# A gated cross-attention and mixture-of-experts kernel: two buffers of raw weights, another order of the attention stage, and one GpSimd chain for three context scales

### Which function is being tuned?

```python
x = x + tanh(g_xattn) * xattn(layernorm(x), ctx, ctx)       # x: 16 x 224 x 512, ctx: 16 x 750 x 512
x = x + tanh(g_ffn) * ffn(layernorm(x), gate_w, w1, w2, w3)

def xattn(x, w1, w2):                        # for each of the 16 batches
    h = einsum('eth,efh->etf', x, w1)
    return einsum('etf,efh->eth', gelu(h), w2)

def ffn(x, gate_w, w1, w2, w3):              # 8 experts, top 2, hidden size 256
    scores = softmax(xf @ gate_w)
    top_scores, top_idx = top_k(scores, 2)
    xs = scale.T[:, :, None] * xf[None]      # scale: the top scores, zero elsewhere
    h = silu(xs @ w1) * (xs @ w3)
    return (h @ w2).sum(axis=0)
```

### What does the change do?

The raw weights get two buffers, loaded two matrices ahead; all matrices pass the same three helpers (the step's own matrix, and one that begins in an odd step and ends in the next). The loops over batches are written out on every engine. GpSimd makes the three scales of a batch's context in one chain of four instructions on three columns, after the third sum. The squares of the context are written over a low half of the context that is free by then, and no longer into a buffer of their own. In the first step the rows are normalised and transposed before the context, through a second PSUM bank. VectorE's routing steps use one broadcast instruction where they had two or four, take the positions one step later, and find the top two ahead of the low half of the rows. A block of 24 products on the identity in every odd step is gone.

```diff
-        w_raw = sb("w_raw", [P, KD * HID])
+        w_raw = [sb(f"w_raw{u}", [P, KD * HID]) for u in range(2)]
...
+        def batches(eng, body):
+            for i in range(B - 1):
                 body(i, i % 2, i // 2)
-            pairs = (B - tail - PEEL) // 2
-            with eng.Fori(0, pairs) as it:
-                if seq:
-                    total, seq.base, seq.n = seq.base + seq.n, it * steps + (seq.base + seq.n), 0
-                body(it * 2 + PEEL, PEEL % 2, it + PEEL // 2)
-                body(it * 2 + (PEEL + 1), (PEEL + 1) % 2, it + (PEEL + 1) // 2)
-                if seq:
-                    assert seq.n == steps, seq.n
...
-            src = ctx_raw[:, AHEAD:AHEAD + 2, :].rearrange("p a d -> p (a d)") if isinstance(n, int) and n == 3 * E - 1 else w_raw[:, :]
-            return src.rearrange("p (k n) -> p k n", k=(KD, KD, KH)[kind])
+            return w_raw[n % 2][:, :].rearrange("p (k n) -> p k n", k=(KD, KD, KH)[kind])
+        def matrix(n):
+            return n, (n - 1) % 3 if n else 2, (n - 1) // 3 if n else E - 1
...
-        def second_matrix(body, i, u, h):
+        def own_matrix(body, i, u, h):
+            body(*matrix(3 * h + u))
+        def split_begin(body, i, u, h):
             if u:
-                body(h * 3 + 2, 1, h)
-        def late_matrix(body, i, u, h):
-            if not u and later(i, 2):
-                body(h * 3 - 1, 1, h - 1)
+                body(*matrix(3 * h + 2))
+        def split_end(body, i, u, h):
+            if not u and i >= 2:
+                body(*matrix(3 * h - 1))
...
-                if later(n, 1):
-                    sp.wait_ge(w_split, n)
+                if later(n, 2):
+                    sp.wait_ge(w_split, n - 1)
                 src, rows, k = ((w1, D, KD), (w3, D, KD), (w2, HID, KH))[kind]
-                sp.dma_start(w_raw[:, :].rearrange("p (k n) -> p k n", k=k), src[bass.ds(e * rows, rows), :].rearrange("(k p) n -> p k n", p=P)).then_inc(w_loaded, 16)
+                sp.dma_start(raw(n, kind), src[bass.ds(e * rows, rows), :].rearrange("(k p) n -> p k n", p=P)).then_inc(w_loaded[n % 2], 16)
...
-            first_matrix(load_weight, 0, 0, 0)
+            for n in range(2):
+                load_weight(*matrix(n))
...
-                if not u and later(i, 1):
-                    first_matrix(load_weight, i, u, h)
...
-                second_matrix(load_weight, i, u, h)
-                if not u:
-                    first_matrix(load_weight, i + 1, 1 - u, h)
+                for n in ((3 * h + 3,) if u else (3 * h + 1, 3 * h + 2)):
+                    if n >= 2:
+                        load_weight(*matrix(n))
...
-            def scale_from(gmax, inv, s, bits=0):
+            def scale_from(gmax, inv, s, bits=0, n=1):
+                exp, exp_i = exp_f[:, 0, 0:n], exp_f[:, 1, 0:n].bitcast(I32)
                 seq.done(g.tensor_scalar(exp_i, gmax.bitcast(I32), 0.5 ** (MANT + 1), None, ALU.mult))
                 seq.hold()
-                seq.done(g.tensor_scalar(exp_f[:, 0:1], exp_i, float(ROOT), float(1 << MANT), ALU.add, ALU.mult))
+                seq.done(g.tensor_scalar(exp, exp_i, float(ROOT), float(1 << MANT), ALU.add, ALU.mult))
                 seq.hold()
-                seq.done(g.tensor_scalar(inv, exp_f[:, 0:1], float((TOP - 1 + bits) << MANT), None, ALU.subtract))
-                return g.tensor_scalar(s, exp_f[:, 0:1], -1.0, float((2 * BIAS + TOP - 1 + bits) << MANT), ALU.mult, ALU.add)
+                seq.done(g.tensor_scalar(inv, exp, float((TOP - 1 + bits) << MANT), None, ALU.subtract))
+                return g.tensor_scalar(s, exp, -1.0, float((2 * BIAS + TOP - 1 + bits) << MANT), ALU.mult, ALU.add)
...
+            def all_rows_scale(i, u):
+                hold(pool, ctx_sum_ready, i * NQ + NQ)
+                scale_from(ctx_sum[:, :], ctx_inv[u][:, :], ctx_s[u][:, :], 0, NQ).then_inc(ctx_scaled, NQ)
...
-                if two:
-                    rows_scale(i + 2, u, 0)
-                    rows_scale(i + 2, u, 1)
                 if later(i, 2):
                     exps(i - 2)
                 if two:
-                    rows_scale(i + 2, u, 2)
-            batches(pool, step, seq, POOL_STEPS)
+                    all_rows_scale(i + 2, u)
...
-                a.activation(squares[0:CR, :].rearrange("p (c d) -> p c d", c=2), ctx_raw[0:CR, 2 * q:2 * q + 2, :], ACT.Square,
+                if later(i, 2):
+                    act.wait_ge(attn_part, (i - 2) * NQ + q + 1)
+                a.activation(ctx_part[i % 2][1][:, 2 * q:2 * q + 2, :], ctx_raw[0:CR, 2 * q:2 * q + 2, :], ACT.Square,
...
             ctx_squares(0, 0)
             ctx_high_part(0, 0, 0)
             ctx_squares(0, 1)
+            xnT_high(0, 0, 0)
+            xnT_high(1, 0, 1, L_ps)
             ctx_squares(0, 2)
             ctxT_out(0, 0, 0)
-            xnT_high(0, 0, 0)
             ctxT_out(0, 0, 1)
+            ctx_tot_out(0)
             ctx_high_part(0, 0, 1)
-            xnT_high(1, 0, 1)
-            ctx_tot_out(0)
             ctx_high_part(0, 0, 2)
...
+                    ctx_high_part(1, 1, 0)
+                    gelu(0, 0, 1)
                     ctx_squares(1, 2)
+                    ctx_tot_out(1)
+                    ctx_high_part(1, 1, 1)
                     act.wait_ge(table_ready, 48)
-                ctx_tot_out(i + 1)
-                late_matrix(late_tot_out, i, u, h)
-                ctx_high_part(i + 1, w, 0)
-                late_matrix(weight_high, i, u, h)
-                ctx_high_part(i + 1, w, 1)
-                gelu(i, u, 1)
+                else:
+                    ctx_tot_out(i + 1)
+                    ctx_high_part(i + 1, w, 0)
+                    ctx_high_part(i + 1, w, 1)
+                    gelu(i, u, 1)
+                split_end(weight_tot_out, i, u, h)
                 ctx_high_part(i + 1, w, 2)
+                own_matrix(weight_squares, i, u, h)
+                split_end(weight_high, i, u, h)
                 ctxT_out(i + 1, w, 0)
                 ctxT_out(i + 1, w, 1)
-                if u:
-                    first_matrix(weight_squares, i, u, h)
+                own_matrix(weight_tot_out, i, u, h)
+                gelu(i, u, 2)
                 if later(i, 1):
                     xfT_out(i * 4, 0)
-                gelu(i, u, 2)
+                own_matrix(weight_high, i, u, h)
+                split_begin(weight_squares, i, u, h)
                 if later(i, 1):
                     xfT_out(i * 4 + 1, 1)
-                if u:
-                    first_matrix(weight_tot_out, i, u, h)
                 ctxT_out(i + 1, w, 2)
                 xnT_high(i * 4 + 2, w, 0)
-                if not u:
-                    first_matrix(weight_squares, i, u, h)
                 ctxT_out(i + 1, w, 3)
-                if u:
-                    first_matrix(weight_high, i, u, h)
                 if two:
                     ctx_squares(i + 2, 0)
                 xnT_high(i * 4 + 3, w, 1)
                 if two:
                     ctx_squares(i + 2, 1)
-                if not u:
-                    first_matrix(weight_tot_out, i, u, h)
                 ctxT_out(i + 1, w, 4)
                 if two:
                     ctx_squares(i + 2, 2)
                 ctxT_out(i + 1, w, 5)
-                if not u:
-                    first_matrix(weight_high, i, u, h)
-                second_matrix(weight_squares, i, u, h)
...
-                for t in range(2):
-                    ins = v.tensor_scalar(dl[:, t, :], mx[:, t, :], mx[:, t, 0:1], None, ALU.subtract)
-                    if t == 0:
-                        seq.done(ins)
-                ins.then_inc(dl_ready, 1)
+                v.tensor_tensor(dl[:, :, :], mx[:, :, :], mx[:, :, 0:1].to_broadcast([TT, 2, E]), ALU.subtract).then_inc(dl_ready, 1)
-                for t in range(2):
-                    for k in range(TOPK):
-                        seq.done(v.tensor_scalar(oh[:, t, k, :], iota_e[:, :], ixf[:, t, k:k + 1], None, ALU.is_equal))
+                seq.done(v.tensor_tensor(oh[:, :, :, :].rearrange("p t k e -> p (t k) e"), iota_e[:, :].rearrange("p (o e) -> p o e", o=1).to_broadcast([TT, 2 * TOPK, E]),
+                                         ixf[:, :, :].rearrange("p t (k o) -> p (t k) o", o=1).to_broadcast([TT, 2 * TOPK, E]), ALU.is_equal))
...
+            norm1(0, 0)
             context_low(0, 0, 0)
-            norm1(0, 0)
             xnT_low(0, 0, 0, 0)
+            xnT_low(0, 1, 0, 1, L_ps)
             context_low(0, 0, 1)
-            xnT_low(0, 1, 0, 1)
             context_low(0, 0, 2)
             dve.wait_ge(tanh_ready, 1)
...
                 j, w = i - 1, 1 - u
                 if later(i, 1):
                     residual(j, w)
-                if not u and later(i, 1):
+                if later(i, 3):
+                    route_pos(i - 3, w, (i - 3) // 2)
+                if later(i, 1):
                     stats2(j)
                 a_low(i, u, 0)
```

(156 more changed lines are left out.)

57 lines of the change are left out of this document (16 added, 41 removed).

### What did one profiled run look like?

The page is one execution under the profiler, slowest core; times in us unless marked ns, Lnnn a source line. Parts: engine busy times, 40 slices in busy tenths (PEclk is TensorE's granted clock), DMA queues, the critical chain, the costliest instruction groups (busy, mean ns, idle before and its releaser), DMA issues.

```text
span 768.5 us, 17661 instructions
## 1 busy us (share of the span) xinstructions
PE 670.2 (87%) x4806; PEld 463.5 (60%) x4807; DVE 439.6 (57%) x1399; ACT 464.6 (60%) x771; POOL 418.1 (54%) x571
## 2 busy tenths in 40 slices
PE   1698987998988889889879889998999999999991
PEld 1676775787766767668768635554555555555550
DVE  3348676777787578788777855445333333333330
ACT  6688886687877768877877533443444444444441
POOL 4323356456565554755665257676555655555552
PEclk9899999999999999999999989999999999999997
DMA  7416745444464354366351346566666666666563
GB/s 195 110 53 183 205 119 139 133 140 115 131 179 102 105 179 125 107 164 195 114 145 52 104 96 124 93 110 106 117 111 111 111 112 111 118 110 115 106 122 56
DMA packets 51362, 94.53 MB, mean 123 GB/s; under 512 B 17024, under 2 KB 25344, under 8 KB 51312
## 3 DMA queue, kind: packets, MB, share of 16 engines
q1 hardware_dynamic: 34096, 60.02, 28.0%
q0 software_dynamic: 16400, 33.89, 24.5%
q10 hardware_dynamic: 816, 0.02, 0.1%
HBM read 61.89 MB, written 32.01 MB: 122 GB/s over the span
## 4 chain that ended last, share of the span: by engine, by line
PE 33%; issue 14%; DMA 13%; DVE 11%; POOL 6%; ACT 5%; DVEq 1%; POOLq 1%; another core or an unknown queue 1%; ACTq 0%; SPq 0%
PE bank L1416 12%; DMA out_rows<-ctx_raw,meta 8%; PE bank L1425 6%; PE bank L1270 4%; PE bank L1258 3%; DMA ctx_raw<-xf_rows,meta 3%; DMA w_raw<-in_L_ffn_w 3%; PE bank L1394 2%; PE bank L1244 2%; ACT squares L609 1%; POOL exp_f L466 1%; DVE w L984 1%; PE bank L1405 1%; POOL ctx_max L479 1%; PE bank L1216 1%
## 5 line engine op out<-in xcount | busy, mean ns | idle before, releaser
L1416 PE MATMUL bank<-w,ctxT 128*128 x756 | 174.8, 381 | 0.9 <-DVE ctxT L1169 0.9
L555 POOL DMA_INDIRECT out_rows<-ctx_raw,meta x63 | 100.3, 1593 | 104.9 <-DMA out_rows<-ctx_raw,meta 90.1
L1270 PE MATMUL bank<-ctx_part,a_part 125*112 125x512 f16 x576 | 139.4, 388 | 9.6 <-DVE a_part L860 9.3
L1258 PE MATMUL bank<-xnT,ctxT 128*125 128x224 f16 x1152 | 128.5, 272 | 6.8 <-DVE xnT L881 4.8
L1258 PEld LDWEIGHTS bank<-xnT,ctxT 128*125 128x125 f16 x1152 | 119.6, 145 | 8.1 <-issue 6.7
L1416 PEld LDWEIGHTS bank<-w,ctxT 128*128 128x128 f16 x756 | 74.3, 98 | 77.0 <-issue 2.9
L650 ACT ACTIVATE ctxT<-bank 128x1000 f16<-128x1000 f16 x96 | 95.6, 1016 | 19.7 <-PE bank L1216 19.6
L1270 PEld LDWEIGHTS bank<-ctx_part,a_part 125*112 125x112 f16 x576 | 73.3, 132 | 51.2 <-DVE x L889 5.1
L803 ACT ACTIVATE ctxT<-bank,cols 128x256 f32<-128x256 f32 x63 | 29.9, 474 | 115.2 <-issue 97.1
L1425 PE MATMUL bank<-w2s,ctxT 128*128 x378 | 91.9, 379 | 2.4 <-DVE ctxT L1174 2.4
L543 POOL DMA_INDIRECT ctx_raw<-xf_rows,meta x66 | 66.9, 1014 | 20.2 <-issue 18.6
(11 more groups left out here) (161 smaller groups left out, 1067.1 us busy)
## 6 DMA issues: line engine op xcount, KB each, us to landing
ctx_raw<-in_ctx SPq DMA_DIRECT2D x48, 448.0 KB
w_raw<-in_L_ffn_w SPq DMA_DIRECT2D x23, 512.0 KB
x<-in_x SPq DMA_DIRECT2D x16, 448.0 KB, 5.6
out_rows<-x SPq DMA_DIRECT2D x16, 448.0 KB, 4.4
xf_rows<-xf SPq DMA_DIRECT2D x16, 448.0 KB
ctx_raw<-in_ctx SPq DMA_DIRECT2D x48, 52.0 KB
meta<-route_table SPq DMA_DIRECT2D x66, 1.0 KB
ctx_raw<-xf_rows,meta POOLq DMA_INDIRECT x66
```

The source lines that it names most:

```text
L555: g.indirect_dma_start(out=out, out_offset=bass.IndirectOffsetOnAxis(ap=meta[n][:, 0:1], axis=0), in_=y_sb[n % 2], in_offset=None, compute ...
L1258: ins = t_.matmul(dst, ctxT[u][:, hc * KD + k, c * CS:c * CS + CR], xnT[u][:, hx, k, :], start=j == 0, stop=j == KD * len(PARTS) - 1)
L1270: ins = t_.matmul(O_ps[t][0:TT, :], a_part[ha][:, c, t * TT:(t + 1) * TT], ctx_part[u][hc][:, c, :], start=c == 0 and (ha, hc) == PARTS[0] ...
L1416: ins = t_.matmul(H_ps[u][:, :], rows, w, start=m == 0, stop=m == KD * len(PARTS) - 1)
```

### What were the times without the change?

| what | value |
|---|---|
| median of 3 runs | 763.14 us (762.88 to 765.45) |
| the profiled execution's own time | 770.2 us |
| its span in the trace | 768.5 us |
| mean granted TensorE clock, share of full speed | 0.973 |
| busy: PE, PEld, DVE, ACT, POOL | 670.2, 463.5, 439.6, 464.6, 418.1 us |
| PE busy in 510 to 768 us (second stage) | 236.79 of 258 us |

### Faster or slower?

The edit saved 7.9% of the run time.

The changed kernel takes 703.65 us (median of 4 runs, 701.31 to 704.53) beside 763.01 us of the kernel before: a ratio of 0.9211 (95% interval 0.9182 to 0.924), 59 us less. The range given was 729 to 762 us. The profiled executions lie further apart, at 768.5 and 699.6 us of span, because the one of the kernel before took 770.2 us, 7 us over its median, and the one of the changed kernel 701.31 us, 2 us under its own.

The account below looks back on a forecast made before the run. TensorE was taken to pace the first stage, until about 445 us. 15 us from the steady steps and 3 us from the front made 18 us, so 763 becomes 745 us, 8 times in 10 between 729 and 762.

Parts of the forecast that it names:

- the lower clock: TensorE without identity products: 24 score products took 4.29 us at it and not 2.47; named only within the slower case.
- What bounds the kernel: First stage, until about 445 us: TensorE sets the pace, busy nearly nine tenths; the second stage's 320 us should stay.
- the wait for the weight squares: Steady steps: TensorE waits 9.1 us for a weight matrix's squares, late behind one raw buffer; two should bring them early.
- the wait for the masks: Steady steps, ahead of the rank products: 8.8 us; VectorE now finds the top two earlier, with fewer instructions.
- the identity products: End of odd steps: 24 products each, 10.5 us in all, go; they fill time ending in the mask wait.
- I count a little over half, 15 us: Steady steps: gain counted from 28.4 us of removable time, since items overlap and a closed gap opens the next.
- the wait ahead of the transposes of the normalised rows: Steady steps: 15.0 us on TensorE that the change leaves or moves, and that may open as other gaps close.
- the wait ahead of the attention products: Steady steps: 7.2 us on TensorE that the change leaves or moves, and that may open as other gaps close.
- The routing: VectorE's top two, found earlier and with fewer instructions, should remove the 8.8 us TensorE waits ahead of the rank products.
- The front: Before the steady steps: 3.16 us wait for squares goes, first score product sooner than 20.25 us; counted 3 us.
- The way to slower: Top-two chain delays second transposes some 2 us in 13 steps and the clock falls: near 775 us; slower 0.12.
- GpSimd's single chain: On GpSimd, not the limit: eight short instructions a step fewer; counted as nothing.

### Why was the prediction wrong: the gain was there, and it was counted at a third?

The prediction was 745 us, from 18 us of gain; the kernel took 703.65 us, 59 us less than before.

The main cause of the outcome is that most of TensorE's waits in the steady steps closed together, and its products no longer paid for the lower clock behind them: over the first stage its idle time fell by 31.6 us, and the remaining products were busy 24.0 us less, about half of it by the clock (an estimate, worked out below). What the gain cannot do without is the new order of the weight pieces on the engines. In the kernel before, VectorE stood 29.6 us in 11 steps at a piece of a weight matrix, with pieces of the rows queued behind it; in the changed kernel it does not stand at a weight piece in 12 steps. With the weight part alone put back the changed kernel took 775.23 us, beside 771.6 us of the kernel before in the same set of runs (ratio of the fast runs 1.0039): the whole gain was gone. It is mostly the places and not the early loads: with two buffers and early loads, but the pieces at their old places, it took 765.52 us. With a single one of the three matrices of every two steps at its old place, at the end of the even step, it took 742.89 us. There VectorE stood 3.27 us in a step; TensorE waited 1.88 and 0.43 us for it and then ran 12 attention products in 5.25 us instead of 2.78, at a granted clock of 0.52, which is close to the lower of its levels, 1.2 of 2.4 GHz.

These runs do not show that the weight order alone brings the gain. In them the new routing order stayed, and it puts the reading of the routing positions behind the weight piece on VectorE. The gate's products, which wait for that reading, lost 12.4 us in the run with one matrix back and nothing in the kernel before. The weight order alone, on the kernel before, was not run.

Step by step:

- What bounds the kernel was right. TensorE sets the pace of the first stage (busy 372.77 of 445.51 us, a little less than the nine tenths that the prediction gave it), and the second stage kept its length, 322.99 and 320.17 us.
- The waits that the prediction listed as removable were the right ones: the wait for the weight squares (9.1 us), the wait for the masks (8.8 us) and the identity products (10.5 us). All 28.4 us went. The step that failed is the sentence "I count a little over half, 15 us": it stood for the steady steps, and from the context total that step 1 makes to the second stage the kernel became 59.5 us shorter. The reason given for the discount, that a closed gap lets the next one open, held only for the wait ahead of the transposes of the normalised rows, which stayed (15.0 us before, 16.3 after); the wait ahead of the attention products (7.2 us) closed as well.
- A term was missing. The lower clock was named only as a danger. The gaps of the kernel before already cost clock: its first stage ran at a mean of 0.97, the changed one at 1.00. The remaining 3077 products were busy for 24.0 us less. An estimate from the two clocks, 0.03 of 445.5 us, gives 13 us of this; the rest is not separated, and a busy time with modelled ends may be shorter only because the groups follow each other more closely.
- The identity products, 24 in every odd step, were thought of as filling time that ends in a wait anyway. In the changed kernel TensorE has no gap at that place: with the block put back the kernel took 715.62 us, and its second stage started 11.4 us later than without.
- The routing was given its share in the 8.8 us ahead of the rank products, of which the masks ended 6.1. With VectorE's old routing order and instructions put back the changed kernel took 729.29 us, and its second stage started 22.9 us later, of which 9.1 us are waits ahead of the rank products and 3.5 us waits for the low half of the rows. So the routing is the second cause, and larger than the wait that showed it.
- The front was counted at 3 us. The context total that step 1 makes moved from 54.02 to 47.48 us, that is by 6.5; the first score products began 2.3 us sooner and took 2.48 us instead of 4.29. The prediction read the 4.29 us as the lower clock, but the granted clock there was 1.00.
- The way to slower (the top-two chain delays the second transposes of the rows, and with gaps still open and no identity products the clock falls, near 775 us) did not come: between 61 and 379 us the transposes wait for ScalarE's copies alone, and the mean clock rose from 0.973 to 0.987. With the weight part put back, the gaps did stay open without the identity products, and the kernel took 775.23 us at a mean clock of 0.945; how much of that the missing products cost was not run.
- GpSimd's single chain for the context scales was counted at nothing. It was not run alone, so that term is not tested; it was in the run with the weight part put back, which gained nothing on the kernel before.
- The loops over batches, written out in the change, were given no term. The kernel before with its loops written out took 763.82 us beside 771.6 us, a ratio of 0.9905, so they are worth about 1%.

So the profiled spans add up: 10.5 for the identity products, 31.6 of idle time, 24.0 of shorter products, 2.8 in the second stage, 68.9 us in all, beside the 59.4 us of the medians. The losses of the put-back runs add up to more than the gain. One reason is seen: the old weight places and the new place of the positions together make a wait that the kernel before does not have.

Two rules bear on this. The Trainium skill, "PSUM — Partial Sum Buffer", section "Engine vs sequencer instructions", says that the queues of ScalarE, VectorE and GpSimd are strictly first in, first out; the trace agrees, for VectorE's residual began only after the 3.27 us wait for a weight piece ahead of it. The Trainium skill, "TensorE: Matmul & The Clock Gate", section "HAM oscillation — how this bites in real kernels", tells of a kernel in which waits of 3 to 5 us for transfers let TensorE's clock fall, so that the next group of products starts slow; here the trace shows the same behind a shorter wait, with the granted clock at 0.65 and then 0.52 behind a gap of 1.88 us.

What stays open: how the 24.0 us divide between clock and closer groups, what the weight order is worth without the new routing order, and what the single chain on GpSimd, the new place of the squares and the new front are worth by themselves.

### What carries over to other kernels?

Side work that has no deadline (here, weight matrices to be split) belongs in an in-order engine's queue where its input is long ready, and not ahead of a piece that another engine waits for; a second buffer pays little until the order uses it (here 10.7 us of the first stage for the early loads and some 53 to 62 for the order, with the new routing in place). When several small waits on the pacing engine have one supplier, look at that supplier's own waits before discounting them: if one cause feeds them, they can close together. Price each gap of TensorE with the products behind it, since they may run at the lower clock. Putting one part of a change back prices that part in the company of the rest; put it alone on the kernel before as well, if its own share is wanted.

### What did the runs show of the hardware?

The price of the clock behind small gaps was not expected. In the run with the even step's matrix at its old place TensorE was busy 5.13 of 7 us at a clock of 1.00, ending in a gap of 1.88 us, and the next 3 and 5 us were granted 0.65 and 0.52. The products lost 2.47 + 0.66 = 3.1 us there, more than the 2.3 us of the gaps themselves.

A long duration was not always a low granted clock: in the front of the kernel before 24 score products took 4.29 us in a stretch whose granted clock reads 1.00, and the next 24 took 4.72 us at 0.50.
